# Layer norm of eight token tiles without GpSimd, and four products of two weight pairs put ahead of M1

**Profile.** How to read it: one execution, slowest core, us unless ns; L and a number is a source line. 1 busy time by engine, 2 the same in 40 slices (tenths; PEclk the granted TensorE clock), 3 DMA queues, 4 the chain that set the end, 5 groups by cost and what they waited for, 6 DMA issues and landing times.

```text
span 1812.9 us, 24809 instructions; the slowest of 8 cores (1805.3 to 1812.9 us)
## 1 busy us (share of the span) xinstructions
PE 1764.7 (97%) x9984; PEld 978.1 (54%) x9984; DVE 900.0 (50%) x1130; ACT 229.6 (13%) x355; POOL 243.4 (13%) x270
## 2 busy tenths in 40 slices
PE   2999999999999999999999999999999999999998
PEld 2444444444444444444444444444444888888887
DVE  6744444444444585444444753333334754466443
ACT  4111122222222200000000011111111000000000
POOL 6222230000000000000000000000000122222221
PEclk9899999999999999999999999999999999999999
DMA  9576764444438543334444822333336765885532
GB/s 290 153 217 216 229 209 124 124 137 140 126 121 276 158 150 117 122 122 133 140 140 155 286 86 96 109 116 116 117 116 207 247 197 175 263 272 186 163 117 71
DMA packets 58016, 296.34 MB, mean 163 GB/s; under 512 B 7600, under 2 KB 7600, under 8 KB 40368
## 3 DMA queue, kind: packets, MB, share of 16 engines
q1 hardware_dynamic: 29376, 167.79, 31.4%
q0 software_dynamic: 28240, 126.89, 19.8%
q10 hardware_dynamic: 288, 0.08, 0.0%
HBM read 227.62 MB, written 67.11 MB: 163 GB/s over the span
## 4 chain that ended last, share of the span: by engine, by line
PE 93%; DMA 3%; DVE 2%; issue 1%; ACT 1%; POOL 0%; DVEq 0%; SPq 0%; ACTq 0%; POOLq 0%
PE ps L293 73%; PE ps L850 19%; DMA sF<-H1S 1%; DMA PS<-sM 1%; DMA sM<-XB 1%; DVE sF L240 1%; DVE sW L240 1%; DMA sF<-X 1%; DVE sST L313 1%; ACT sF L390 0%; PE ps L369 0%; ACT sM L352 0%; DVE sM L335 0%; DVE sM L912 0%; ACT sST L322 0%
## 5 line engine op out<-in xcount | busy, mean ns | idle before, releaser
L293 PE MATMUL ps<-sF,sW 128*128 128x512 bf16 (+1 forms) x6272 | 1357.3, 379 | 4.0 <-DVE sW L240 2.1
L293 PEld LDWEIGHTS ps<-sF,sW 128*128 128x128 f16 x6272 | 613.7, 98 | 746.2 <-issue 9.1
L240 DVE TENSOR_TENSOR sW<-sW 128x1024 f16<-128x1024 f16 (+1 forms) x480 | 446.1, 960 | 168.1 <-DMA sW<-W 127.1
L850 PE MATMUL ps<-sW,sF 128*128 128x256 f16 x3584 | 393.7, 273 | 3.5 <-DVE sW L240 2.0
L850 PEld LDWEIGHTS ps<-sW,sF 128*128 128x128 bf16 x3584 | 351.2, 98 | 46.0 <-issue 4.4
L542 DVE TENSOR_TENSOR sM<-ps,sM 128x512 f32<-128x512 f32 x80 | 55.3, 691 | 331.1 <-ACT sM L537 331.1
L598 DVE TENSOR_TENSOR sM<-ps,sM 128x512 f32<-128x512 f32 (+1 forms) x160 | 109.8, 687 | 119.6 <-PE ps L293 119.6
L537 ACT ACTIVATE sM<-ps 128x512 f32<-128x512 f32 x80 | 47.8, 597 | 606.1 <-PE ps L293 606.1
L240 DVE TENSOR_TENSOR sF<-sF 128x2048 bf16<-128x2048 bf16 (+2 forms) x92 | 101.9, 1169 | 2.9 <-DMA sF<-H1S 2.0
L579 ACT ACTIVATE sM<-sM,sCN 128x512 bf16<-128x512 f32 x64 | 46.0, 721 | 242.3 <-DVE sM L598 242.3
L547 DVE TENSOR_TENSOR sM<-ps,sM 128x512 f32<-128x512 f32 x80 | 54.8, 685 | 22.6 <-PE ps L293 22.6
(11 more groups left out here) (39 smaller groups left out, 347.6 us busy)
## 6 DMA issues: line engine op xcount, KB each, us to landing
sW<-W SPq DMA_DIRECT2D x48, 1024.0 KB, 8.7
sW<-WC SPq DMA_DIRECT2D x32, 1024.0 KB, 7.5
sW<-WX SPq DMA_DIRECT2D x32, 512.0 KB, 6.9
sW<-WZ SPq DMA_DIRECT2D x32, 512.0 KB, 6.6
sW<-W SPq DMA_DIRECT2D x32, 512.0 KB, 6.5
sW<-WO SPq DMA_DIRECT2D x16, 1024.0 KB, 7.9
X1S<-sM POOLq DMA_DIRECT2D x16, 512.0 KB, 7.4
sF<-X POOLq DMA_DIRECT2D x8, 1024.0 KB, 9.8
```

The source lines that it names most:

```text
L240: return line.do(lambda e: e.tensor_tensor(out, a, b, ALU.subtract if sub else ALU.add), c)
L293: return e.matmul(ps[bank][:], sW[:, c0 + k * 128:c0 + (k + 1) * 128], rhs[:, k * TH:(k + 1) * TH], start=st0, stop=last, skip_group_check ...
L850: return e.matmul(ps[bank][:, lo:lo + CW], lhs[:, k * TH + tp * 128:k * TH + (tp + 1) * 128], w[:, k * CW:(k + 1) * CW], start=start, stop ...
```

**Timings so far.**

| | before |
|---|---|
| time, median of 3 | 1817.83 us (1816.61 to 2179.19) |
| profiled execution | 1814.43 us, span 1812.9 us |
| spans of the eight cores | 1805.3 to 1812.9 us |
| granted TensorE clock, mean of each core | 0.992 to 0.997 |
| PE busy | 1764.7 us (97%) |
| DVE busy | 900.0 us (50%) |
| ACT busy | 229.6 us (13%) |
| POOL busy | 243.4 us (13%) |

**Task.**

```python
xn = layernorm(x)                              # x: 8192 x 2048, eps 1e-5
# branch 1 (W_x, W_dt and b_dt do not reach the output)
xz = xn @ W_in.T                               # 2048 -> 8192, split in x1 and z
y = (x1 @ conv_w.T) * D                        # 4096 -> 4096
a = (y * silu(z)) @ W_out.T                    # 4096 -> 2048
# branch 2
h = relu(xn @ W1.T + b1)                       # 2048 -> 4096
h = relu(h @ W2.T + b2)                        # 4096 -> 4096
f = h @ W3.T + b3                              # 4096 -> 2048
return x + a + f
```

**Change tried.** VectorE normalises tiles 0, 1, 3, 5, 6 and 7, ScalarE tiles 2 and 4; GpSimd none (before: 1, 3 and 5). For ScalarE's tiles VectorE writes the negated mean and ScalarE multiplies it by the reciprocal deviation itself. The list of the prologue is in another order: `S` is the statistics, `R` the reciprocal deviation, `N` the normalisation on VectorE, `N_act` that on ScalarE, `E` the copy out of PSUM. The half copies (5, 0) and (6, 0) go from ScalarE to VectorE. M2 of pair 0, then M5 of pair 0, M2 of pair 1 and M5 of pair 1 stand ahead of M1 of pair 0 (before: M2 of pair 0, M5 of pair 0, M1 of pair 0, and M5 and M2 of pair 1 after M3 and M4 of pair 0). The form of M4, a difference of two blocks in two pieces, goes from GpSimd to VectorE (`early_forms`), behind the first combination `make_d` of pair 0.

```diff
--- before.py
+++ after.py
@@ -336,12 +336,18 @@
                 xtm(j), xt(j), sST[:, sbase + 24:sbase + 25], sST[:, sbase + 27:sbase + 28],
                 ALU.subtract, ALU.mult), c)
 
-        def nmr_dve(j):
+        def negmean_dve(j):
             sbase = j * 32
-            dve.need(tk_rstd[j])
-            tk_nmr[j] = dve.do(lambda e: e.tensor_scalar(
-                sST[:, sbase + 28:sbase + 29], sST[:, sbase + 24:sbase + 25],
-                sST[:, sbase + 27:sbase + 28], -1.0, ALU.mult, ALU.mult), c_dve)
+            dve.need(tok_a[j])
+            tk_neg[j] = dve.do(lambda e: e.tensor_scalar(
+                sST[:, sbase + 29:sbase + 30], sST[:, sbase + 24:sbase + 25], -1.0, None, ALU.mult), c_dve)
+
+        def nmr_act(j):
+            sbase = j * 32
+            act.need(tk_rstd[j], tk_neg[j])
+            tk_nmr[j] = act.do(lambda e: e.activation(
+                sST[:, sbase + 28:sbase + 29], sST[:, sbase + 29:sbase + 30], AF.Copy, bias=0.0,
+                scale=sST[:, sbase + 27:sbase + 28]), c_act)
 
         def norm_act(j):
 
@@ -353,7 +359,9 @@
                 xtm(j), xt(j), AF.Identity, bias=sST[:, sbase + 28:sbase + 29],
                 scale=sST[:, sbase + 27:sbase + 28]), c_act)
 
+        tok_a = {}
         tk_nmr = {}
+        tk_neg = {}
         tk_tr = {}
         tr_tok = {}
 
@@ -404,89 +412,96 @@
             tok = w_op(dve, c_dve, by_tile(out, t), by_tile(xn[a], t), by_tile(xn[b], t), sub)
             form[(0, m)], form_tok[(0, m)] = out, [tok]
 
-        tok_a = {}
-
         def S(j):
             tok_a[j] = stats_dve(j)
 
+        def N(j):
+            norm(j, dve, c_dve)
+
+        def N_act(j):
+            nmr_act(j)
+            norm_act(j)
+
+        def R(j):
+            rstd_act(j, tok_a[j])
+
+        def E(j, q, line=act):
+            evac_tr(j, q, line)
+
 
         S(0)
-        rstd_act(0, tok_a[0])
+        R(0)
         S(1)
-        rstd_act(1, tok_a[1])
-        norm(0, dve, c_dve)
-        norm(1, pool, c_pool)
+        R(1)
+        N(0)
         transposes(0)
         S(2)
-        rstd_act(2, tok_a[2])
-        evac_tr(0, 0, act)
-        evac_tr(0, 1, act)
+        negmean_dve(2)
+        N(1)
         transposes(1)
+        E(0, 0)
+        E(0, 1)
+        R(2)
+        N_act(2)
+        transposes(2)
         S(3)
-        rstd_act(3, tok_a[3])
-        nmr_dve(2)
-        norm_act(2)
-        norm(3, pool, c_pool)
-        transposes(2)
-        evac_tr(1, 0, act)
-        evac_tr(1, 1, act)
+        R(3)
+        E(1, 0)
+        E(1, 1)
         S(4)
-        rstd_act(4, tok_a[4])
-        nmr_dve(4)
+        negmean_dve(4)
+        N(3)
         transposes(3)
-        evac_tr(2, 0, act)
-        evac_tr(2, 1, act)
-        norm_act(4)
+        R(4)
+        N_act(4)
         S(5)
-        rstd_act(5, tok_a[5])
-        norm(5, pool, c_pool)
-        evac_tr(3, 0, act)
-        evac_tr(3, 1, act)
+        E(2, 0)
+        E(2, 1)
         transposes(4)
+        R(5)
+        E(3, 0)
+        E(3, 1)
         S(6)
-        rstd_act(6, tok_a[6])
-        evac_tr(4, 1, act)
-        evac_tr(4, 0, act)
-        norm(6, dve, c_dve)
+        N(5)
         transposes(5)
+        R(6)
+        E(4, 1)
+        E(4, 0)
+        S(7)
+        N(6)
+        E(5, 1)
+        R(7)
+        E(5, 0, dve)
         transposes(6)
-        S(7)
-        evac_tr(5, 1, act)
-        rstd_act(7, tok_a[7])
-        evac_tr(5, 0, act)
-        evac_tr(6, 1, act)
         w_sum(0, 2)
-        w_sum(0, 5)
-        norm(7, dve, c_dve)
+        for si in range(3):
+            form[(si, 2)], form_tok[(si, 2)] = xn["11"], [tk_evac["11"][-1]]
+        product((0, 2), 0, 2, 1, 0, [])
+        N(7)
+        transposes(7)
+        E(6, 1)
+        E(7, 1)
         gran[8] = gran[9] = tk_norm[6]
         gran[10] = gran[11] = tk_norm[7]
         load_ready(-1, 5)
-        tile_form(1, 0)
-        for si in range(3):
-            form[(si, 2)], form_tok[(si, 2)] = xn["11"], [tk_evac["11"][-1]]
-        product((0, 2), 0, 2, 1, 0, [])
-        transposes(7)
-        evac_tr(6, 0, act)
-        evac_tr(7, 1, act)
-        tile_form(3, 0)
-        tile_form(1, 1)
-        tile_form(3, 1)
-        w_sum(0, 1)
-        evac_tr(7, 0, dve)
-        tile_form(1, 2)
-        tile_form(1, 3)
-        tile_form(3, 2)
-        tile_form(3, 3)
+        w_sum(0, 5)
+        w_sum(1, 2)
+        E(6, 0, dve)
+        w_sum(1, 5)
         for si in range(3):
             form[(si, 5)], form_tok[(si, 5)] = xn["22"], [tk_evac["22"][-1]]
-
-        for i in range(2):
-            pool.need(tk_evac["21"][-1], tk_evac["11"][-1])
-            lo = i * 2048
-            t = w_op(pool, c_pool, OUT4[:, lo:lo + 2048], xn["21"][:, lo:lo + 2048],
-                     xn["11"][:, lo:lo + 2048], True)
-            form_tok.setdefault((0, 4), []).append(t)
-        form[(0, 4)] = OUT4
+        E(7, 0, dve)
+        for t in range(4):
+            tile_form(1, t)
+        w_sum(0, 1)
+        product((0, 5), 0, 5, 0, 0, [])
+        product((1, 2), 0, 2, 4, 1, [bank_tok[4]])
+        product((1, 5), 0, 5, 3, 1, [])
+        for t in range(4):
+            tile_form(3, t)
+
+        def early_forms():
+            f_sum(0, 4, OUT4, xn["21"], xn["11"], True, F16, 2, 4096, [tk_evac["21"][-1], tk_evac["11"][-1]])
 
         def late_forms():
             f_sum(0, 6, xn["12"], xn["12"], xn["11"], False, F16, 2, 4096,
@@ -659,8 +674,8 @@
 
             si, _ = pairs[g]
             a, b, c = banks(g)
-            product((g, 5), si, 5, a, g, [tk_c22.get(g - 2)])
-            if g > 0:
+            if g > 1:
+                product((g, 5), si, 5, a, g, [tk_c22.get(g - 2)])
                 product((g, 2), si, 2, b, g, [tk_c11.get(g - 2), tk_s2.get(g - 2)])
             if between is not None:
                 phase_c(between)
@@ -721,10 +736,12 @@
                 if g > 0:
                     phase_c(g - 1)
                 snap_b(g)
-                if g + 1 < NG:
+                if 0 < g < NG - 1:
                     w_sum(g + 1, 5)
                     w_sum(g + 1, 2)
                 make_d(g)
+                if g == 0:
+                    early_forms()
                 if g + 1 < NG:
                     w_sum(g + 1, 1)
                 make_e(g)
```

**Estimate beforehand.** TensorE was taken to bound the kernel from about 58 us on, so only the prologue could win: about 7 us won, 1 to 2 us of stalls given back, net 6 us, 1817.2 - 6 = 1811 us, range 1806 to 1817 us.

**After the run.** Change in run time: -0.39%.

| | before | after |
|---|---|---|
| time, median | 1817.22 us | 1809.38 us (1806.15 to 1810.24) |
| ratio to before | 1 | 0.9961, 95% interval 0.995 to 0.9972 |
| profiled execution, its span | 1814.43 us, 1812.9 us | 1810.24 us, 1808.6 us |
| spans of the eight cores | 1805.3 to 1812.9 us | 1797.7 to 1808.6 us |
| PE busy | 1764.7 us | 1760.8 us |

The change makes the kernel 0.39% faster (0.28 to 0.50%): 1817.22 x 0.0039 = 7.1 us. The ratio is that of the fast executions alone and leaves out one of the kernel before at 2179.19 us, so it is not the quotient of the two medians.

A forecast was written before the change was run, and what follows sets the result against it.

The forecast's parts named there:

- VectorE's lost time, about 9 us beside GpSimd: Prologue: beside GpSimd a normalisation takes 5.37 us, not 1.33, and two weight sums take 6.26 us; 4.0 + 4.9 us lost.
- The share of that loss that the end sees: Prologue: what the change wins there should reach the kernel's end whole; about 7 us won before what is given back.
- The starting points: Pair 0: M2 around 41 to 44 us, M5 from about 46.5 us; three products done at 50 to 52, before 57.7 us.
- The clock: TensorE's first real products: the clock stretch at 0.50 is kept, so a product costs up to 3.4 us there.
- What is given back, 1 to 2 us: TensorE stalls because the form of M4 costs VectorE about 2.4 us ahead of the forms of M6 and M7.
- The other side, 1820 us: VectorE's longer queue keeps TensorE waiting some 8 us and the slow clock lasts longer; about 1820 us, no separate chance given.

**Why the prediction was right.**

The forecast was 1811 us (1806 to 1817) and the measured time 1809.38 us; the forecast gain was 6 us, the measured one 7.1 us.

**The main cause of the gain** is that VectorE no longer loses time beside GpSimd's work, above all beside GpSimd's form of M4. In the kernel before, two weight sums beside it take 6.26 us; with this one form moved to VectorE, and nothing else changed, they take 1.22 us, and the kernel is 5.4 us faster than before (ratio 0.997, 0.9958 to 0.9982), although VectorE has 2.4 us more to do. The new order of products adds 1.4 us to that at a common mark early in the stream (the start of ScalarE's copy of M2 of pair 2: 72.4 to 70.9 us, medians of the eight cores, before 77.2 us). The move of the three normalisations off GpSimd adds 0.3 us more (70.6 us), less than the cores differ among themselves. That is its worth behind the other two parts and not by itself: with the new order in place and the form of M4 left on GpSimd, the same move brought the mark 3.7 us earlier (76.3 to 72.6 us).

**VectorE's lost time, about 9 us beside GpSimd.** Right as a mechanism, and now shown by itself: three extra GpSimd instructions in the changed kernel, whose output nobody reads, made it 14 us slower. VectorE's normalisations beside them took 5.2 to 6.4 us instead of 1.34 us and ended 1.07 to 1.08 us behind the end of GpSimd's instruction. The Trainium skill says in "SBUF — State Buffer", section "SBUF: two separate sides", that a VectorE instruction in a 2-port performance mode or with two inputs in SBUF shares one pair of ports with GpSimd as an exclusive lock, which whoever starts first keeps for the whole instruction. The traces agree, with 1.07 us behind the end as the number; that the normalisation runs in such a mode no run here shows.

**The share of that loss that the end sees.** The prediction counted 4.0 us for the normalisation of tile 6 and 4.9 us for the weight sums and drew one sum of them. That step was loose: the two do not add up. Taking away the 4.9 us brought 5.4 us at the mark and taking away the 4.0 us brought 3.7 us, each on top of the new order, but both together brought 5.7 us. With both gone, tile 7 is normalised at 41.3 us instead of 44.3 us (core 4 of each), but its transposes then stand in TensorE's queue behind M2 of pair 0, which takes 3.62 us there instead of 1.89 us. They start at 44.15 us instead of 44.56 us, VectorE waits 2.00 us for them, and M5 of pair 0 starts at 46.40 us instead of 46.43 us. The prediction's own path had M2 at 41 to 44 us and M5 at about 46.5 us, so it had this end right; it did not see that M5 could start there with the normalisations left on GpSimd as well. That the queue and the slow M2 eat the gain is read from the traces; putting the transposes ahead of M2 was not tried.

**The starting points.** M5 of pair 0 was forecast at about 46.5 us and starts at 44.4 to 46.6 us on the eight cores. Three products were forecast done at 50 to 52 us; with 1.73 us for M5 of pair 0 and M2 of pair 1 each they are done at 46.4 + 2 x 1.73 = 49.9 us.

**The clock.** Here the prediction was wrong, to the good side. It kept the stretch at 0.50, with up to 3.4 us for a product. (Its sum counted on less: two products of 3.4 us from 46.5 us end at 53.3 us, not at 50 to 52 us.) The granted clock was 1.00 on all eight cores from 45 us on, with TensorE at work there almost without a pause. The order of products has part in it: with the new layer norm and the form of M4 on VectorE but the old order, TensorE paused 1.24 and 2.33 us between products, the clock dropped again (0.68 in 55 to 60 us on one core), and the kernel was only 1.6 us faster than before (ratio 0.9991, 0.998 to 1.0001). On that core the slow products cost about 1.8 us and the longer waits about 2.2 us, an estimate from its rows. The same order alone in the kernel before brought nothing in the times (1.0002, 0.9991 to 1.0012) and 1.0 us at the mark. So the order paid only where VectorE was early enough for TensorE to go on.

**What is given back, 1 to 2 us.** The size was right: TensorE waits 0.78 us, up to 63.56 us, for VectorE's combination of pair 1, and the nine products ahead of it take 16.38 us where 9 x 1.73 us are 15.6 us, together 1.6 us. No row names what the 0.8 us inside the nine products wait for.

**The other side, 1820 us.** VectorE's longer queue did hold TensorE back, but by at most these 1.6 us and not by 8 us.

Left open: the whole is 7.1 us by the times and 6.6 us by the mark. The difference is within the interval of the times.

**What to carry to other kernels.**

A helper instruction on GpSimd is not free because its own output is early: look in the trace for VectorE instructions of the same form with two very different durations, and set their ends beside the ends of GpSimd's instructions. Before you sum up the time lost, ask which part reaches the next engine: here removing two losses of 4 and 5 us one at a time was worth 3.7 and 5.4 us, and removing both was worth 5.7 us, since another queue stood behind them. What a part is worth depends on what is already changed, so remove the parts in more than one order before you name one useless. Work put ahead to fill a gap was worth more than the gap where TensorE's clock stayed up with it, and nothing where VectorE was too late to let TensorE go on.

**What the runs showed of the hardware.**

- A normalisation or a weight sum on VectorE that met a running GpSimd instruction waited for its end. Normalisations (float32 in, bf16 out, 128x2048) ended 1.07 to 1.08 us behind it, a weight sum of 0.68 us ended 0.5 us behind it (40.58 + 3.93 = 44.51 us against 34.33 + 9.64 = 43.97 us, in the change with the form of M4 back on GpSimd).
- The statistics of VectorE (BATCH_NORM_STATS2) did not wait: 2.46 us for four, beside GpSimd and without it.
- The same normalisation of a tile takes 7.23 to 7.36 us on GpSimd, 2.09 us on ScalarE and 1.34 us on VectorE.
- After pauses of 1.24 and 2.33 us between products (the change with the old order of products) the granted clock fell back from 1.00 to the lower level for part of the next 10 us, on every core of that run; with pauses of 0.82, 0.56 to 0.95 and 1.12 us (the form of M4 alone moved) or of 0.82 us (the whole change) it stayed at 1.00 from 50 us on. What decides between the two is open.
- The granted clock of a row does not always give TensorE's pace: on core 3 of the changed kernel it is 1.00 in the stretch 40 to 45 us, and M2 of pair 0 takes 3.62 us there, as on core 4, where it is 0.51; a later product takes 1.73 us on both.
